# A key projection moved among the score maxima of a fused attention kernel

### What is the reference?

```python
q = split_heads(layernorm(x) @ W_Q + b_Q)      # 32 x 64 x 256
k = split_heads(ctx @ W_K + b_K)               # 32 x 1601 x 256
v = split_heads(ctx @ W_V + b_V)
scores = einsum('bhqd,bhkd->bhqk', q, k) / sqrt(16)
weights = softmax(scores)                      # over 1601 keys
x = x + combine(einsum('bhqk,bhkd->bhqd', weights, v)) @ W_O + b_O
...                                            # time mixing, feed-forward
```

### What was edited?

One list is altered. The first of the last four key projections (output half 1, key group 0) is no longer emitted after the maxima; it is appended to the list that is spread evenly among the 26 maxima, which then has 11 members instead of 10. All engines follow the new order.

```diff
@@ -71,7 +71,7 @@
     early, after = 2, 4
     last = k[-after:]
     others = v[early:early + 2] + [("F",)] + v[early + 2:] + k[:-after]
-    return v[:early] + spread(others, maxima) + last[:2] + [("M",)] + last[2:]
+    return v[:early] + spread(others + last[:1], maxima) + last[1:2] + [("M",)] + last[2:]
```

### What did one profiled run look like?

How to read it: one execution, slowest core, us unless ns; L and a number is a source line. 1 busy time by engine, 2 the same in 40 slices (tenths; PEclk the granted TensorE clock), 3 DMA queues, 4 the chain that set the end, 5 groups by cost and what they waited for, 6 DMA issues and landing times. The chain is left out here.

```text
span 1640.8 us, 54137 instructions
## 1 busy us (share of the span) xinstructions
PE 1545.2 (94%) x23612; PEld 1146.0 (70%) x23612; DVE 1047.4 (64%) x2140; ACT 964.9 (59%) x1713; POOL 282.1 (17%) x229
## 2 busy tenths in 40 slices
PE   5989999999999999999999999999997489999997
PEld 3557777776767777777776777777775378888886
DVE  5476666666666666666666666666667656666651
ACT  3456666666666666666666666666653345545442
POOL 4441111122211111112221111111100101111100
PEclk9989999999999999999999999999998789999998
DMA  6434444444444444444544444444331200000000
GB/s 204 141 112 120 117 115 120 113 109 141 108 105 105 118 117 115 118 112 112 137 113 105 105 115 116 116 118 118 70 88 37 77 1 7 7 7 7 7 7 13
DMA packets 84251, 150.70 MB, mean 92 GB/s; under 512 B 41744, under 2 KB 50208, under 8 KB 84016
## 3 DMA queue, kind: packets, MB, share of 16 engines
q1 hardware_dynamic: 82896, 146.65, 33.8%
q10 hardware_dynamic: 1120, 0.59, 0.1%
HBM read 64.29 MB, written 4.19 MB: 42 GB/s over the span
## 5 line engine op out<-in xcount | busy, mean ns | idle before, releaser
L782 DVE TENSOR_REDUCE mx<-ring 128x1 f32<-128x512 f32 x768 | 487.3, 683 | 229.8 <-PE ring L928 229.4
L735 ACT ACTIVATE PR<-sc 128x512 f32<-128x512 f32 (+1 forms) x832 | 451.1, 598 | 96.6 <-PE sc L956 92.5
L672 POOL TENSOR_TENSOR cTl<-ctx_w,cTh 128x1024 f16<-128x1024 f32 x120 | 198.8, 1656 | 872.5 <-ACT cTh L698 861.1
L956 PEld LDWEIGHTS sc<-QS,KS 128*128 128x128 f16 (+1 forms) x3328 | 217.7, 99 | 60.8 <-issue 2.3
L956 PE MATMUL sc<-QS,KS 128*128 128x128 f16 (+1 forms) x3328 | 256.1, 220 | 1.8 <-ACT PR L735 0.9
L972 PE MATMUL out_ps<-PR,V 128*32 128x64 f32 x13312 | 252.6, 222 | 4.6 <-issue 1.8
L193 DVE SCALAR_TENSOR_TENSOR Kl<-ring,bk_c,Kh 128x512 f16<-128x512 f32 x240 | 152.1, 634 | 159.5 <-ACT Kh L188 159.5
L928 PE MATMUL ring<-KS,QS 96*128 96x512 f16 x768 | 251.3, 383 | 2.7 <-DVE mx L782 2.7
L972 PEld LDWEIGHTS out_ps<-PR,V 128*32 128x32 f32 x13312 | 205.9, 110 | 64.9 <-ACT PR L735 34.6
L200 ACT COPY V<-ring 128x512 f32<-128x512 f32 (+1 forms) x217 | 120.4, 555 | 192.3 <-PE ring L181 192.3
L188 ACT ACTIVATE Kh<-ring,bk_c 128x512 f16<-128x512 f32 x240 | 143.0, 596 | 149.0 <-PE ring L166 143.7
(11 more groups left out here) (186 smaller groups left out, 1681.2 us busy)
## 6 DMA issues: line engine op xcount, KB each, us to landing
ctx_w<-in_ctx_T SPq DMA_DIRECT2D x32, 1601.0 KB, 7.6
KS<-Kh SPq DMA_DIRECT2D x512, 100.1 KB, 2.2
KS<-Kl SPq DMA_DIRECT2D x256, 100.1 KB, 2.2
QS<-q_rows SPq DMA_DIRECT2D x192, 16.0 KB, 1.9
xN<-in_x SPq DMA_DIRECT2D x4, 512.0 KB, 10.6
out_dram<-res SPq DMA_DIRECT2D x8, 256.0 KB, 2.1
q_rows<-qh SPq DMA_DIRECT2D x2, 512.0 KB, 2.6
q_rows<-ql SPq DMA_DIRECT2D x2, 512.0 KB, 3.1
```

The costliest lines, as they stand in the source:

```text
L672: pool.tensor_tensor(cTl[n % 2][:, :, w], ctxT[n % 2][:, :, w], cTh[n % 2][:, :, w], ALU.subtract).then_inc(ctx_split, 1)
L735: act.activation(PR[p_buf(b, t)][0:m, 512 * (j % 2):512 * (j % 2) + 512], sc[j % SC][0:m, :], ACT.Exp).then_inc(exped, 1)
L782: dve.tensor_reduce(mx[:, p, g:g + 1], bank[:, :], AX.X, ALU.max).then_inc(out_ring["B"], 1)
L956: last = pe.matmul(sc[j % SC][0:r, P * i:P * i + P], KS[b.par][:, p, P * t:P * t + r], QS[b.n % 3][:, p, :], start=True, stop=True)
```

### How long did it take before?

| | |
|---|---|
| median of 3 executions | 1643.61 us (1643.29 to 1645.2) |
| profiled execution, its span | 1642.6 us, 1640.8 us |
| TensorE (PE) busy | 1545.2 us, 94% |
| VectorE (DVE) busy | 1047.4 us, 64% |
| ScalarE (ACT) busy | 964.9 us, 59% |
| GpSimd (POOL) busy | 282.1 us, 17% |
| mean granted TensorE clock | 0.98 |

### What happened to the run time?

New time over old: 1.0049, so close to no change.

The changed kernel takes 1650.12 us (median of 6, 1648.19 to 1650.96) against 1642.24 us of the kernel before, measured beside it: ratio 1.0049, 95% interval 1.0033 to 1.0065. It is slower by 7.9 us, where 11 us of gain were forecast.

A forecast was written before the change was run, and what follows sets the result against it. The prediction took TensorE to bound the kernel. At most 17 us saved at two bank waits, against some 4 us given back before the turning, led it to 1631 us, 8 in 10 between 1620 and 1648.

The forecast's parts named there:

- TensorE bounds the attention: Through nearly the whole attention TensorE's busy tenths read 9, VectorE's 6, ScalarE's 5 or 6; only idle TensorE time counts.
- The slack before the turning: Between the maximum's parts being ready and the turning's start: 1.38 us before the change, 0.4 us left after it.
- given back: At the chain to the turning, with the projection's low half ahead of the last reductions: some 4 us of the gain lost.
- bad case: VectorE gets through the chain about 1 us late in 30 batches: 30 us waited, 17 saved, 1656 us; slower 0.13.
- Both waits should go: Bank waits at the last small-column product and following key projection vanish: 0.6 us a batch, 17 us at most.
- the thinning: Among the 26 maxima, 11 other uses instead of 10, so TensorE does other work while VectorE reduces; no separate size.
- case for a slowdown: The late VectorE chain before the turning, about 1 us in each of 30 batches: 1656 us; slower 0.13.
- The likeliest case: Over the whole kernel, 17 us at most saved at the bank waits, some 4 us given back at the turning: 1631 us.

### Why was the prediction wrong?

In what follows k4 is the moved key projection, k5 and k6 the two behind it. The turning is TensorE's transposing of the parts of the maximum, which VectorE makes once it has reduced a batch's last score blocks. The products are the multiplications with the values that share its step. A use is one piece of work that takes one bank of the ring of four. The distances are from start to start on TensorE, as means over 25 batches.

**That TensorE bounds the attention held.** TensorE is at 9 tenths before and after, and every change of the time of a batch is found again as time between two pieces of its work.

**The slack before the turning, put at 0.4 us, was mis-sized, and this is the main cause of the slowdown.** In every batch TensorE now waits for the parts of the maximum, which VectorE finishes too late: 0.40 us more a batch, against 0.09 us saved. The prediction saw the danger (k4's low half stands ahead of the last reductions on VectorE) and counted some 4 us in all as given back, and 30 us in its bad case. In fact there was no slack. In the batch looked at (times in us of the changed kernel's profile) VectorE idled 0.90 us for k4's high half, which ScalarE writes, worked 0.75 us on the low half, and had the parts ready at 723.29, when TensorE had all but finished the products before the turning, which then began at 723.43. Turning and products took 1.83 us a batch instead of 1.43. With that low half cut from 512 to 65 columns on VectorE and nothing else altered they took 1.49 us, and the kernel 1639.6 us instead of 1650.1: 10.5 us, more than the whole loss of 7.9 us. The place behind the products is not to blame: put there in the kernel before, where the maximum is ready in time, it made 1644.6 us of 1641.9, within the noise, and 0.05 us a batch.

The prediction does not say how it came to 0.4 us. Two paths race from the start of the last small score product (the one on 65 columns), here in one batch of each kernel. Before, VectorE had the parts 2.36 us after it, and TensorE reached the turning after 3.74 us: 1.38 us of slack. In the changed kernel VectorE takes 2.64 us, and TensorE would be there after 2.44 us, an estimate from the run with the narrow low half, where it did not wait. That makes 0.2 us too late. So most of the slack went on TensorE: the wait for a bank, k4 itself and a block of scores used to stand between the small product and the turning, and now only k5 and the products do.

The Trainium skill, "PSUM — Partial Sum Buffer", section on engine and sequencer instructions, calls VectorE's queue a strict FIFO. The trace agrees: the last small product's reduction started at 722.17, some 1.5 us after the product had started (720.65), and behind k4's low half and a full maximum.

**"Both waits should go" failed as well; it was the gain that was counted on.** These are the waits for a free bank at the last small product and at k4. Their 0.6 us a batch had been read rightly, except that k4 waited for the reduction of the maximum four uses back, whose bank it takes, and not two. With k4 moved two uses forward and all the rest left in its place, the 0.61 us vanished and the kernel took 1634.1 us, although its turning took just as long (1.83 us). But the change also spreads 11 uses instead of 10 over the maxima, and the last two full maxima ahead of k4 then stand directly before it. Three older reductions had piled up behind the low half of an earlier projection (716.75 to 718.62), so TensorE's weight loads waited 0.33 us for a bank at the second of these maxima and 0.50 us at k4. 0.52 of the 0.61 us stayed. The prediction took the thinning for a relief and did not follow which use had held each bank before.

**The prediction's case for a slowdown was the right one in kind.** It named this late chain on VectorE, with 1 us in each batch and 1656 us; it was about a third of a microsecond, and little was saved against it. The likeliest case had the two terms the wrong way round: 17 us gained and 4 lost, where the distances on TensorE give 30 times 0.09, 3 us gained, and 30 times 0.40, 12 us lost. Of the 22 us between the two sums, 14 are gain that did not come and 8 are cost that was not counted.

### What carries over to other kernels?

When a use is moved forward in an order that all engines share, follow it on every engine: it fills a gap on the one that bounds the kernel, but its evacuation now stands ahead of the next result on the engine that empties the banks. Work out the ready time of the result that closes the loop with each wait in front of it, the one on a third engine too, and work out as well how much sooner the bounding engine now asks for it. And where an even spread places the neighbours, one more member moves them all: insert at the one place first, then redistribute, so that the two effects are measured apart.

### What did the runs show that was not expected?

The recorded idle time understates this wait of TensorE. In one batch of the changed kernel the matmul engine shows 0.16 us before the turning (4.7 us in 26 times from 200 to 1200 us, 0.18 each), but removing the wait gave 0.34 us a batch. The rest lies inside the modelled ends of the products: where the turning did not wait it started 0.93 us after them, 0.17 us ahead of their recorded end at 1.10 us. So start-to-start distances are the measure to use. In the other direction, the 0.33 and 0.50 us before the weight loads of a maximum and of k4, 0.83 us together, cost 0.52 us.

Where TensorE turns the maximum also decides when ScalarE can do its exponentials: with the turning behind k6 instead of before it, the last products of a batch took 1.25 us to the next scores instead of 1.55, which no wait for the maximum accounts for. The changed kernel took 1637.7 us with that, and with k4 moved alone the same step took it from 1634.1 to 1620.8 us.
